# Compact routing weights, a reordered first gate, 32-row updates and extra identity turns in a macaron block

### What does this kernel compute?

```python
x = x + 0.5 * ffn(layernorm(x)); x = x + attn(layernorm(x)); x = x + 0.5 * ffn(layernorm(x))

def ffn(x, ...):                                   # E = 8 experts, K = 2
    logits = einsum('bsd,de->bse', x, gate_w) + gate_b
    probs = softmax(logits, axis=1)                # over the tokens of a batch
    vals, idx = top_k(probs, 2)
    h = relu(einsum('bsd,edo->ebso', x, w1) + b1)  # every expert on every token
    h = relu(einsum('ebso,eop->ebsp', h, w2) + b2)
    y = relu(einsum('ebso,eop->ebsp', h, w3) + b3)
    onehot = one_hot(idx, E)
    w_tok = einsum('bske,bsk->bse', onehot, vals)
    ind = onehot.max(axis=2)
    v = einsum('ebso,bse->eo', y, w_tok)           # one vector for each expert
    return einsum('bse,eo->bso', ind, v)

def attn(x, ...):                                  # H = 16 query heads, DK = DV = 64
    w = softmax(einsum('bshd,btd->bhst', q, k) / sqrt(DK))
    return einsum('bhst,btd->bshd', w, v).reshape(B, S, H * DV) @ Wo + bo
```

### Which lines change?

- The picks and weights of 16 tiles and 8 experts become one 128 x 128 block without padding to 32 columns, so one transpose and one transfer take the place of four. x is laid out with four consecutive tokens to a partition.
- The head's gate is reordered; statistics come in halves, and GpSimd waits until all four normalized batches are there.
- The last unit of each stage works by halves, an update multiplies 32 rows, and a mask replaces the four copies and the zeroing of the block-diagonal matrix.
- `warm` turns the identity on TensorE at five places.

```diff
-x[b].rearrange("(j p) d -> p j d", p=P)             # load, and out the same
+x[b].rearrange("(p j) d -> p j d", p=P)
 def send_weights(f, g, turned):
-    for j in range(TPB):
-        sp.dma_start(wd[:, TPB * g:TPB * (g + 1), j, :], turned[SLOT * j:SLOT * j + E, :]
...
+    sp.dma_start(wd[g].rearrange("e b j t -> (e b j) t"), turned).then_inc(s["wd_written"], 16)
 def x_low(f, b):
-    pool.wait_ge(s["xnT_ready"], b + 1 - 2 * f)
+    pool.wait_ge(s["x_high"], b + 1)
...
 def head():                                          # GpSimd
-    pool.memset(indp[:, :, :], 0.0)
-    pool.memset(rzb[:, 1, :, :], 0.0).then_inc(s_pads, 1)
+    pool.wait_ge(F[0]["xn_done"], TPB)
     x_low(0, 0)
     x_low(0, 1)
     weight_low(0)
+    weight_low(1)
     x_low(0, 2)
-    weight_low(1)
...
+def warm(bank, count):                               # TensorE
+    for _ in range(count):
+        pe.transpose(bank[:, 0:P], ident[:, :], ident[:, :])
 pe.wait_ge(s_id, 1)
+warm(turned_bank(2), 36)
...
+def last_layer3(f, u):
+    s, e = F[f], u % E
+    wait_unit(pe, f, "layer3", u)
+    pair = expert_pair(f, 3, u)
+    for k in range(2):
+        pe.wait_ge(s["h2_high"], 2 * u + k + 1)
+        pe.matmul(pair[:, k, :], whi[:, 2, e, :], h2h[:, k, :], start=True, stop=False)
+        pe.matmul(pair[:, k, :], wlo[:, 2, e, :], h2h[:, k, :], start=False, stop=False)
+        pe.wait_ge(s["h2_ready"], 2 * u + k + 1)
+        pe.matmul(pair[:, k, :], whi[:, 2, e, :], h2l[:, k, :], start=False, stop=True).then_inc(s["l3_done"], 1)
 def turn_weights(f, g, bank):
-    pe.wait_ge(s["picked"], g + 1)
-    turn(bank, lambda k: GW[f][g]["wp"][:, TPB * k:TPB * (k + 1), :].rearrange("p t e -> p (t e)")
-         ).then_inc(s["picks_transposed"], 1)
-def turn_picks(f, g, bank):                          # four transposes, called for each group
...
+    pe.wait_ge(s["wtk_ready"], g + 1)
+    pe.transpose(bank, wtk[:, g, :, :].rearrange("p e t -> p (e t)"), ident[:, :]).then_inc(s["picks_transposed"], 1)
+def turn_indicators(bank):                           # two transposes, one for each group
...
 def head():                                          # TensorE, the new order
+    warm(turned_bank(2), 8)
+    for b in range(TPB):
...
+        turn_x(0, b, turned_bank(b))
...
+    for b in range(TPB):
         logits(0, b, head_pair("logits")[:, 0, :])
...
+        mm = pe.matmul(head_pair("rows")[:, 1, e:e + 1], wraw[1][:, P * e:P * (e + 1)], bcol[:, R_B1 + e:R_B1 + e + 1],
...
+    layer1(0, 0)
     turn_probs(0, 0, head_pair(("turn_probs", 0))[:, 0, :])
+    layer1(0, 1)
...
+    warm(head_pair(("layer2", 0))[:, 0, :], 20)
+    turn_weights(0, 0, head_pair(("turn_probs", 0))[:, 1, 3 * P:4 * P])
     layer2(0, 0)
...
 def update(f):                                       # TensorE
+    warm(expert_pair(f, 2, NU - 1)[:, 0, :], 24)
     pe.wait_ge(s["v_ready"], 1)
...
-    for b in range(B - 3 if f == 0 else B):
+    for b in range(B - 2 if f == 0 else B):
 def apply_update(f, b):
-    pe.matmul(bank[:, :], turned1[:, 0, b, :], VB.rearrange("p j d -> p (j d)"), start=True, stop=True
+    rows = slice(SLOT * (b % TPB), SLOT * (b % TPB + 1))
+    pe.matmul(bank[:, :], indT[rows, b // TPB, :], VB[rows].rearrange("p j d -> p (j d)"), start=True, stop=True,
+              tile_position=(rows.start, 0)).then_inc(s["update_done"], 1)
 def attention():                                     # TensorE
+    apply_update(0, B - 2)
+    apply_update(0, B - 1)
+    warm(psX[1], 16)
     x_turn(0, psX[1])
-    apply_update(0, B - 3)
-    apply_update(0, B - 2)
     k_proj(0, psX[0])
-    apply_update(0, B - 1)
     v_proj(0, psX[1])
 def attention():                                     # ScalarE
+    act.activation(gst[:, 1, 3:4], epsb[:, 0:1], ACT.Sqrt)
     copy_update(1)
 def head():                                          # VectorE
...
-    split1_high(0, 0)
     inverted_sum(0, 0)
-    split1_low(0, 0)
...
     choose_first(0, head_pair(("turn_probs", 0)))
+    split1(0, 0)
     split1(0, 1)
 def choose_first(f, banks):
-    choice_link(taken_probs(banks[:, 0, :], pt))      # four copies
...
-        dve.tensor_tensor(GW[f][0]["wp"][:, :, 0:E], ind, pt, ALU.mult).then_inc(s["picked"], 1)
...
 def update(f):                                       # VectorE
-    link(dve.tensor_reduce(vv[:, 0, :], vacc[:, :, :], AX.X, ALU.add))
-    link(dve.tensor_tensor(vv[:, 1, :], bcol[:, R_B3:R_B3 + E], wsum[:, :], ALU.mult))
-    link(dve.tensor_tensor(vv[:, 0, :], vv[:, 0, :], vv[:, 1, :], ALU.add))
-    dve.tensor_scalar(vrep[:, :, 0:E], vv[:, 0:1, :].to_broadcast([P, TPB, E]), 0.5, None, ALU.mult
+    dve.tensor_reduce(vv[:, :], vacc[:, :, :], AX.X, ALU.add).then_inc(s["v_chain"], 1)
...
+    dve.scalar_tensor_tensor(out=vrep, in0=vv[:, :].unsqueeze(1).to_broadcast(tiles), scalar=0.5,
...
-    for j in range(TPB):
-        ins = dve.tensor_copy(VB[SLOT * j:SLOT * (j + 1), j, :], psX[0][SLOT * j:SLOT * (j + 1), 0:P])
+    dve.tensor_tensor(VB, psX[0][:, 0:P].unsqueeze(1).to_broadcast(whole), mask[:, :].unsqueeze(2).to_broadcast(whole),
+                      ALU.mult).then_inc(s["VB_ready"], 1)
```

More of the change, by code:

```diff
@@ L361, in macaron_kernel @@
                 4: [("y_back", B - 1), ("turn", 6), ("logits", 5)],
-                5: [("moments", 7), ("logits", 6), ("root", 7)],
-                6: [("invert", 7), ("normal", 7)],
+                5: [("moments", 8), ("logits", 6), ("root", 8)],
+                6: [("invert", 8), ("normal", 7)],
                 7: [("turn", 7)],
@@ L406, in macaron_kernel @@
                      "layer3": lambda f, u: [(F[f]["l3_drained"], u + 1)], "sums": lambda f, g: [(s_sz, NQ)],
-                     "turn": lambda f, b: [(F[f]["xnT_ready"], b + 1 - 2 * f)],
+                     "turn": lambda f, b: [(F[f]["x_high"], b + 1)],
                      "logits": lambda f, b: [(F[f]["lgs_rows"], rows_count(f, b))],
@@ L410, in macaron_kernel @@
                      "turn_probs": lambda f, g: [(F[f]["probs_taken"], 1)],
[L411 to L416, removed]
+                     "picks": lambda f, g: [(F[f]["wT_ready"], 2), (F[f]["ind_taken"], 1), (F[f]["wsum_done"], 1)]}
+        use0("rows", (s_bc, 1), (s_b2, 1))
+        for b in range(0, TPB, 2):
+            use0(("turns", b), (F[0]["x_high"], b + 2))
         use0("logits", (F[0]["gate_exp"], 1))
-        for b in range(2, TPB):
-            use0(("turn", b), (F[0]["xnT_ready"], b + 1))
         use0(("layer1", 0), (F[0]["h1_ready"], 1))
-        use0("W2b1", (s_b2, 1))
         use0(("layer1", 1), (F[0]["h1_ready"], 2))
-        use0(("turn_probs", 0), (F[0]["wtk_ready"], 1))
+        use0(("turn_probs", 0), (F[0]["wT_ready"], 1))
         use0(("layer2", 0), (F[0]["relu2_done"], 2))
-        use0(("picks", 0), (F[0]["wT_ready"], 1))
         for kind, arg in unit_steps(0):
@@ L447, in head_pair, with turned_bank @@
             return ring[slot0(name)]
-        PARTS = [slice(0, NT // 2), slice(NT // 2, NT), slice(0, TPB), slice(TPB, 3 * TPB), slice(3 * TPB, NT), slice(0, NT // 2),
+        def turned_bank(b):
+            return head_pair(("turns", b - b % 2))[:, b % 2, :]
+        PARTS = [slice(0, 2 * TPB), slice(2 * TPB, NT // 2), slice(NT // 2, NT), slice(0, TPB), slice(TPB, 3 * TPB), slice(3 * TPB, NT), slice(0, NT // 2),
                  slice(NT // 2, NT - TPB), slice(NT - TPB, NT)]
@@ L690, in _ @@
             units(0)
-            zero_VB(0)
             weight_low(3)
@@ L731, in layer3 @@
                 s = F[f]
+                if u == NU - 1:
+                    last_layer3(f, u)
+                    return
                 pe.wait_ge(s["h2_high"], 2 * u + 2)
@@ new lines, in turn_weights @@
+                pe.transpose(bank, wtk[:, g, :, :].rearrange("p e t -> p (e t)"), ident[:, :]).then_inc(s["picks_transposed"], 1)
+            def turn_indicators(bank):
+                for g in range(GROUPS):
+                    mm = pe.transpose(bank[:, P * g:P * (g + 1)], ind[:, TPB * TPB * g:TPB * TPB * (g + 1), :].rearrange("p t e -> p (t e)"),
+                                      ident[:, :])
+                return mm
+            def head():
+                warm(turned_bank(2), 8)
+                for b in range(TPB):
+                    if b % 2 == 0:
+                        wait_drained0(pe, ("turns", b))
+                    turn_x(0, b, turned_bank(b))
+                pe.wait_ge(s_gb, 16 * (1 + TPB))
+                wait_drained0(pe, "logits")
+                for b in range(TPB):
+                    logits(0, b, head_pair("logits")[:, 0, :])
@@ L814, in early_gate @@
                     else:
-                        pe.wait_ge(s["picked"], 1)
-                        turn(bank, lambda k: GW[1][0]["wp"][:, TPB * k:TPB * (k + 1), :].rearrange("p t e -> p (t e)")
-                             ).then_inc(s["picks_transposed"], 1)
+                        turn_weights(1, 0, bank[:, 0:P])
             def first_turns():
@@ L1073, in relu2 @@
                 e = R_B2 + u % E
```

(126 more changed lines are left out.)

228 lines of the change are left out of this document (88 added, 140 removed).

### What does the profiler show before the change?

How to read it: one execution, slowest core, us unless ns; L and a number is a source line. 1 busy time by engine, 2 the same in 40 slices (tenths; PEclk the granted TensorE clock), 3 DMA queues, 4 the chain that set the end, 5 groups by cost and what they waited for, 6 DMA issues and landing times.

```text
span 1081.3 us, 17793 instructions
## 1 busy us (share of the span) xinstructions
PE 1029.0 (95%) x6728; PEld 626.6 (58%) x6728; DVE 757.1 (70%) x1044; ACT 629.2 (58%) x905; POOL 691.2 (64%) x370
## 2 busy tenths in 40 slices
PE   4799998789999999999999999999999999998996
PEld 2667886356556546555565555545555555676883
DVE  6779897687767467475486578555747728689994
ACT  4495555448567456465466458467745566674551
POOL 5365566357778587587578668755858667654562
PEclk9799999889999999999999999999999999999998
DMA  5540530000010001000110010001000103513412
GB/s 161 150 144 22 196 118 0 20 1 22 22 40 23 21 23 41 21 22 23 33 30 22 21 41 22 21 22 41 22 21 23 42 23 99 195 58 111 165 40 78
DMA packets 36347, 59.51 MB, mean 55 GB/s; under 512 B 10502, under 2 KB 23847, under 8 KB 36263
## 3 DMA queue, kind: packets, MB, share of 16 engines
q1 hardware_dynamic: 36192, 58.35, 17.8%
q10 hardware_dynamic: 70, 0.02, 0.0%
HBM read 55.20 MB, written 2.62 MB: 53 GB/s over the span
## 4 chain that ended last, share of the span: by engine, by line
PE 85%; DVE 7%; POOL 3%; issue 2%; ACT 1%; DMA 1%; SPq 0%; DVEq 0%; POOLq 0%
PE ring L978 19%; PE ring L707 7%; PE ring L713 7%; PE ring L709 7%; PE ring L922 6%; PE ring L941 6%; PE ring L947 5%; PE ring L943 5%; PE ring L945 5%; PE ring L988 5%; PE ring L956 3%; PE ring L904 2%; PE ring L879 1%; POOL sum_picksT L602 1%; PE ring L906 1%
## 5 line engine op out<-in xcount | busy, mean ns | idle before, releaser
L602 POOL TENSOR_TENSOR sum_picksT<-sum_picksT,P_wb 128x1024 f32<-128x1024 f32 x128 | 322.6, 2521 | 18.6 <-POOL sum_picksT L602 0.4
L1614 DVE TENSOR_REDUCE mx<-ring 128x2 f32<-128x1024 f32 x256 | 299.1, 1225 | 39.9 <-PE ring L922 39.7
L1255 ACT ACTIVATE P_wb<-ring 128x1024 f32<-128x1024 f32 x256 | 262.2, 1027 | 63.4 <-PE ring L947 36.4
L602 POOL TENSOR_TENSOR sum_picksT<-P_wb 128x1024 f32<-128x1024 f32 x64 | 153.1, 2392 | 192.3 <-ACT P_wb L1255 192.3
L645 POOL TENSOR_TENSOR R<-t,R 128x512 fp32r<-128x512 f32 x128 | 165.3, 1313 | 134.4 <-ACT R L1081 134.3
L978 PE MATMUL ring<-P_wb,t 128*32 128x512 f32 x2048 | 225.6, 592 | 0.0
L978 PEld LDWEIGHTS ring<-P_wb,t 128*32 128x32 f32 x2048 | 66.5, 110 | 152.9 <-issue 152.3
L1076 ACT ACTIVATE t<-ring,bcol 128x512 f32<-128x512 f32 x128 | 81.5, 685 | 101.5 <-PE ring L713 94.9
L1267 ACT COPY OZ<-ring 128x512 f32<-128x512 f32 x64 | 37.3, 584 | 148.7 <-PE ring L978 142.3
L707 PE MATMUL ring<-R,whi 128*128 128x512 f32 x320 | 104.8, 409 | 9.5 <-DVE MR L1386 4.0
L922 PE MATMUL ring<-R 64*128 64x512 f32 x512 | 106.5, 408 | 1.8 <-DVE R L1608 1.0
(11 more groups left out here) (187 smaller groups left out, 1416.0 us busy)
## 6 DMA issues: line engine op xcount, KB each, us to landing
P_wb<-wd SPq DMA_DIRECT2D x64, 512.0 KB, 4.7
rzb_indp<-rzd SPq DMA_DIRECT2D x64, 256.0 KB, 3.8
xs<-in_L_attn_x SPq DMA_DIRECT2D x8, 256.0 KB, 5.3
zrc<-SZ SPq DMA_DIRECT2D x128, 2.0 KB, 1.7
out<-xs SPq DMA_DIRECT2D x8, 256.0 KB, 2.4
sum_picksT<-in_L_ffn_w SPq DMA_DIRECT2D x2, 512.0 KB, 5.0
MR<-mT SPq DMA_DIRECT2D x62, 4.0 KB
t<-in_L_ffn_w SPq DMA_DIRECT2D x1, 512.0 KB, 5.5
```

The source lines that it names most:

```text
L602: pool.tensor_tensor(US[:, g % 2, c, :, :], first, PU[:, TPB * c + t, :, :], ALU.add).then_inc(s_ua, 1)
L1255: act.activation(PU[:, u, :, :], ring[slot(("scores", g, u))][:, :, :], ACT.Exp, scale=SCALE).then_inc(s_exp, 1)
L1614: dve.tensor_reduce(mx[:, :, u] if g else mx0[:, u // TPB, :, u % TPB], ring[slot(("max", g, u))][:, :, :], AX.X, ALU.max).then_inc(s_max, 1)
```

### How fast was the old version?

| | |
|---|---|
| median of 3 runs (lowest to highest) | 1081.63 us (1081.34 to 1083.86) |
| profiled execution, its span | 1083.12 us, 1081.3 us |
| TensorE matmul busy | 1029.0 us, 95% |
| VectorE, GpSimd, ScalarE busy | 757.1, 691.2, 629.2 us |
| TensorE busy, 35.00 to 44.40 us | 7.26 us, granted clock 0.64 |
| TensorE busy, 186.50 to 205.50 us | 12.91 us, granted clock 0.75 |
| TensorE busy, 1060.00 to 1081.30 us | 12.09 us, granted clock 0.81 |

### Did it help?

The kernel now needs 1.8% less time.

The changed kernel takes 1062.64 us (median of 4 runs, 1061.87 to 1063.59) against 1081.55 us for the kernel before in the same session: a ratio of 0.9821, 95% interval 0.9804 to 0.9838, or 18.9 us. Its profiled execution took 1063.59 us with a span of 1061.9 us, 19.4 us under the 1081.3 us of before. It was the slowest of the four. So about half of the gain is less busy time and half less waiting.

What follows compares the result with a forecast made beforehand. TensorE was taken to set the pace through most of the kernel, with gains where it waits: head 6, stages 2, passage 4 and end 4 us, 16 us in sum, so 1081.6 becomes 1066 us, range 1059 to 1074.

Steps and rivals of the forecast that it cites:

- The head: Start of the kernel to the first weighted reduction, which was to start about 6 us earlier than 44.41 us.
- the step that moved W2·b1: In the head, this 2.43 us product moves from ahead of the probabilities' turn into time when they are not ready.
- The spread of the routing weights: In the head, routing weights were to come some 7 us earlier.
- The step that put 4 us on the logits: In the head, GpSimd's subtractions start only after the first tokens' normalization, taking about 4 us off the logits.
- The stages: Inside both expert stages, nine TensorE transposes of about 0.11 us and some small VectorE operations go: 2 us in all.
- The passage from the first experts to attention: Shared updates, table load, shorter vector chain and two updates off the path: 4 us, after an allowance for added turns.
- The allowance for the 24 added turns of the identity: In the passage, a deduction, its size not given, for these turns delaying the real transpose; the 4 us is after it.
- taking the last two updates off the path between the turned x and the first query projection: In the passage, these updates leave that path, with the query projection at 205.48 us before; no separate size given.
- updates that share the array: In the passage, four 32-row updates can share the array, where two updates in four matmul pieces took 3.80 us.
- the table load: In the passage, the Sqrt table load of 1.28 us moves into the wait.
- The end: Shared updates leave 8 x 0.69 = 5.5 us of adds; with the halved last unit, less about 1 us: 4 us.
- The strongest rival: Added turns at the lower clock delay real work while 32-row updates run one after another: 1085 us; slower 0.02.

### Why was the prediction right in its sum, and where its steps were not?

The forecast was 1066 us within 1059 to 1074 us, from 1081.6 us; measured were 1062.64 us. The direction held, and the gain of 18.9 us is 3 us more than the forecast 16 us. The main cause is the head: in the two profiles the first weighted reduction of the first expert stage starts at 35.77 us instead of 44.41 us, 8.64 us of the 19.4 us between the spans. The second is the end, 17.45 us down to 12.74 us. That the sum came so near is partly luck: against their forecasts the head gave 2.6 us more, the stages 2.3 us more, the end 0.7 us more and the passage 2.3 us less.

**The head, forecast at 6 us, gave 8.64 us.** The first logits came 5.41 us sooner (the largest-logit reduction at 15.83 us instead of 21.24 us), the choice of experts gained 3.00 us more behind them (at 21.77 us instead of 30.18 us, counting the four copies that opened it before), and from there to the first weighted reduction it was 14.00 us instead of 14.23 us. The 3.00 us bear out the step that moved W2·b1, a product for the second layer's bias: its 2.43 us stood between the logits and the choice and are gone from the chain. The spread of the routing weights was issued at 28.33 us instead of 39.00 us, 10.7 us sooner where 7 us were forecast, but then the reduction stood behind VectorE's own splits. The step that put 4 us on the logits, all for a normalization that GpSimd no longer stalls, mistook a needed part for a sufficient one, and it put nothing on an earlier start: the normalization began at 8.08 us instead of 9.74 us, with its statistics by halves, which no run tested alone. The stall was real. In the kernel before, GpSimd's subtractions (POOL) and VectorE's normalization (DVE) interlock, in the timeline:

```profile
12.06 6.16 DVE L1423 TENSOR_SCALAR xn<-xs,mv,rstd 128x128 f32<-128x128 f32 x8 [0.18 <-PE ring L797]
...
13.33 2.50 POOL L618 TENSOR_TENSOR R<-OT_xnT,R 128x512 fp32r<-128x512 f32 x2 [9.30 <-ACT OT_xnT L1101]
...
15.78 2.35 POOL L613 TENSOR_TENSOR wlo<-sum_picksT,whi 128x1024 fp32r<-128x1024 f32 x1
```

Eight pieces take 6.16 us there and 2.14 us in the changed kernel. But with GpSimd's wait as the only change to the kernel before, the normalization ended 4 us sooner and the largest-logit reduction only 0.61 us sooner (20.63 against 21.24 us), and the kernel took 1084.06 us, no gain on 1081.81 us in that session. With the wait taken out of the changed kernel it took 1067.68 us, 5 us more, and the first weighted reduction came 3.64 us later, 1.63 us of it by a W2·b1 at a granted clock of 0.50 instead of 1.00. So the wait is needed and is not enough: it pays only with the rest of the change. Which part of the rest is less clear. In the new order all four batches are turned first and ScalarE takes the turned copies ahead of weights and high parts; that order alone put back cost 2.10 us up to the first weighted reduction, but the kernel's 1064.99 us is not clear of the full change. Putting W2·b1 and both first layers back ahead of the probabilities delayed the choice by 4.67 us in the profile of a run of 1073.86 us, but two other runs of that kernel, 1064.50 and 1064.77 us, show no cost. The costs overlap and don't add up. The traces show that the chain runs through normalization, logits, probabilities and choice; how much each half of the new order is worth is not shown.

**The stages, forecast at 2 us for both by transposes and small operations that go, gave 4.3 us**: 1.63 us in the first stage's units and 2.70 us from the first query projection to the last layer 3. Of the latter, 0.7 us is a full clock that came earlier in the first scores (at 214.15 us, 20.66 us after the first projection; 21.38 us before). No run split the other 3.6 us.

**The passage from the first experts to attention, forecast at 4 us, gave 1.72 us** in the profiled execution, where its granted clock was 0.84. Two terms were mis-sized in it. The allowance for the 24 added turns of the identity was too small: with the turns the first update starts 4.53 us after the last layer 3 (4.27 us before), and without them 3.04 us. The vector was ready at 178.70 us and the real transpose, behind the turns, started at 180.54 us. The other was taking the last two updates off the path between the turned x and the first query projection: that path got longer, from 5.62 us to 6.25 us, because both projections ran at the lower clock in that execution (granted 0.53), 2.00 and 1.80 us where they took 1.02 and 1.00 us. The terms for updates that share the array and for the table load held: from the first update to the turn of x it is 5.64 us, 8.25 us before.

Most of the miss is the clock's. The changed kernel without GpSimd's wait has the same passage, and in its profile the granted clock was 1.00 there. In its chain the turns behind the last layer 3, the first updates and the first query projection are these:

```profile
180.44 2.62 PE ring L675 x24
...
183.95 1.18 PE ring L861 x8
...
194.73 0.47 PE ring L886
```

That passage is 14.29 us, 3.85 us under the 18.14 us of before; the first update came 3.51 us after the last layer 3, the projections took 1.12 and 1.00 us and the path behind the turned x 5.13 us. So the forecast 4 us nearly came about at the full clock; why executions differ in the clock here is open.

**The end, forecast at 4 us, gave 4.71 us.** With each update over all 128 rows, the eight took 7.13 us one after another, where 32 rows each let four start together and all take 3.62 us; that end stretch was 14.03 us against 12.74 us, and the kernel took 1067.28 us. So sharing the array is 1.3 us of the 4.7 us at the end. In that kernel the pieces also had the full clock, 1.00 where it was 0.72 before, which took the eight from 9.82 us to 7.13 us. After that VectorE's adds, which read the updates from PSUM, are the limit: eight take 4.87 us and end at 1058.70 us, where TensorE was done at 1056.29 us. The Trainium skill, page "TensorEngine Tiling (Array Packing)", section "PSUM Bottleneck", says that after a fourfold speedup of TensorE emptying PSUM may become the bottleneck; the trace agrees, with those 4.87 us.

**The strongest rival** was that the added turns run at the lower clock ahead of real work while the updates don't overlap. The first half happened, in the passage and by 1 us at the end; the second did not. The turns' own worth is unsettled: without them the kernel took 1064.66 us, and its interval overlaps that of the full change. In the two profiles they cost 0.90 us in the passage and leave 1.77 us to the stretch behind it, and at the end a granted clock of 0.91 instead of 0.50 bought only 0.24 us, because without them the real transpose came 1.46 us after the last layer 3 and with them 2.45 us.

### What carries over to other kernels?

When one engine stalls another on the critical path, moving the offender can just move the stall, as it did in the kernel before: look at what it will run against next, and whether the order behind the freed step can use the time. Before TensorE's waits are filled with empty work, check that the wait is longer than the filling, and that the chain waits for TensorE and not for the engine that takes its results: here the filling held up a real transpose by 1.84 us, and its net worth stayed unsettled. Small products that share no rows can share the array, and then, as here, the engine that empties PSUM can set the pace. Before a stretch of one profile is read as the worth of an edit, compare its granted clock: the same passage took 14.29 us at 1.00 and 16.42 us at 0.84.

### What did the runs show of the hardware that I had not expected?

VectorE operations with both inputs in SBUF waited out whole GpSimd operations, even for one column. These are of the kernel before:

```profile
21.63 1.29 POOL L618 TENSOR_TENSOR R<-OT_xnT,R 128x512 fp32r<-128x512 f32 x1
...
21.96 0.98 DVE L1431 TENSOR_TENSOR gst<-gst,gbc 128x1 f32<-128x1 f32 x1
...
22.98 0.16 DVE L1432 TENSOR_TENSOR gst<-gbc,gst 128x1 f32<-128x1 f32 x1
```

The first addition ends 0.02 us after GpSimd's operation (22.94 and 22.92 us), and the same kind of operation alone takes 0.16 us. With GpSimd's wait as the only change, the same two additions took 1.42 and 1.18 us under two other GpSimd operations. In the changed kernel the value stands in PSUM, and its operations keep their size under GpSimd's subtraction of 15.32 to 20.01 us:

```profile
15.32 4.69 POOL L605 TENSOR_TENSOR wlo<-sum_picksT,whi 128x1024 fp32r<-128x1024 f32 x2 [0.17 <-ACT whi L1077]
...
16.56 0.23 DVE L1439 TENSOR_SCALAR ring<-ring,gbc 128x1 f32<-128x1 f32 x1
```

The Trainium skill, page "SBUF — State Buffer", section "Who interferes with whom", says that a VectorE instruction with two SBUF inputs contends with a GpSimd instruction that reads SBUF, and that the port pair they share is an exclusive lock. The trace agrees: 0.98 us against 0.16 and 0.23 us. Two SBUF tensors are not the only case: the normalization reads one tensor and two columns of scalars, and two of its pieces took 3.63 us under GpSimd.

Two executions of one kernel could also differ by 9 us: with W2·b1 and the first layers put back ahead of the probabilities, one took 1064.50 us and another 1073.97 us, at mean granted clocks of 0.993 and 0.978. Which of TensorE's waits decides this was not found.
